# ScalarE's order of work in a patch tokenizer: the first-layer GELUs split around the second-layer GELUs

### What is the reference?

```python
x = (x - mean) / (1e-06 + std)
x = x / math.sqrt(P)
x = _conv2d(x, conv1_w, conv1_b)                 # 3 -> 64 channels
residual = x
x = _group_norm(x, gn1_g, gn1_b)
x = jax.nn.gelu(x, approximate=False)            # first-layer GELU
x = _conv2d(x, rconv1_w, rconv1_b)               # 64 -> 64 channels, 3x3
x = _group_norm(x, gn2_g, gn2_b)
x = jax.nn.gelu(x, approximate=False)            # second-layer GELU
x = _conv2d(x, rconv2_w, rconv2_b)
x = residual + x
x = _conv2d(x, proj_w, proj_b, stride=P, pad=0)
```

### What was edited?

The four first-layer GELUs of ScalarE's turn are split. Patches 2 and 3 stay at its head; patches 0 and 1 move behind the four second-layer GELUs, directly ahead of the cast `high1`, which reads all four. The instructions, their operands, their waits on semaphores and the other engines' programs stay as they are, but `gelu1` is called twice, so its two leading waits are issued twice.

```diff
-            def gelu1(m, s):
+            def gelu1(m, s, ks):
                 act.wait_ge(p_gn, m + 1)
                 need(act, p_img, m - 1)
-                for k in (2, 3, 0, 1):
+                for k in ks:
                     op = act.activation(g1[s][:, k, :], c1p[s][k // 2][:, (k % 2) * PIX:(k % 2) * PIX + PIX], ACT.Gelu,
                                         bias=gn[s][:, 1, 0, k:k + 1], scale=gn[s][:, 0, 0, k:k + 1])
                     if k % 2:
                         op.then_inc(p_g1, 1)
...
                 n = i * 2 * GO + u
                 if u + 2 < OCTS:
-                    gelu1(n + 2, u % 2)
+                    gelu1(n + 2, u % 2, (2, 3))
                 if 1 <= u <= OCTS:
                     gelu2(n - 1, (u - 1) % 2)
                 if u + 2 < OCTS:
+                    gelu1(n + 2, u % 2, (0, 1))
                     high1(n + 2, u % 2)
```

### What does the profiler show before the change?

One profiled execution on the slowest core, in us unless ns is written; L12 is line 12 of the kernel. 1 busy time (PEld: TensorE's weight loads), 2 busy tenths in 40 slices (PEclk: granted clock), 3 DMA queues, 4 the chain that ended last, 5 costly groups with the idle time before them and its releaser, 6 DMA issues. The chain is left out here.

```text
span 1555.0 us, 51185 instructions
## 1 busy us (share of the span) xinstructions
PE 1378.3 (89%) x20779; PEld 856.7 (55%) x20779; DVE 869.3 (56%) x2978; ACT 849.6 (55%) x1489; POOL 607.5 (39%) x311
## 2 busy tenths in 40 slices
PE   2999989989999899989998999999865488799995
PEld 1787755545555455545554555555644357466674
DVE  6555745555555555555555555655216635766765
ACT  5454436666776666657665767767312124435442
POOL 3000025666666666656665666666420000000000
PEclk9999989999999999999999999999976587799998
DMA  4757343434444434443443444443250010012100
GB/s 108 226 143 186 93 111 96 105 100 112 104 111 110 107 95 114 107 105 99 110 111 90 109 109 107 109 113 85 56 152 2 1 31 3 15 48 61 30 0 16
DMA packets 63483, 139.53 MB, mean 90 GB/s; under 512 B 13532, under 2 KB 20723, under 8 KB 63237
## 3 DMA queue, kind: packets, MB, share of 16 engines
q1 hardware_dynamic: 62132, 133.13, 33.0%
q10 hardware_dynamic: 1136, 3.31, 0.7%
HBM read 75.44 MB, written 10.48 MB: 55 GB/s over the span
## 5 line engine op out<-in xcount | busy, mean ns | idle before, releaser
L421 PE MATMUL bank<-imgs,r_h 64*64 64x450 f16 (+2 forms) x7056 | 408.2, 373 | 15.3 <-issue 11.0
L583 ACT ACTIVATE g<-bank,gn 128x256 f32<-128x256 f32 x392 | 189.4, 564 | 270.2 <-DVE gn L807 270.2
L871 POOL TENSOR_TENSOR vv<-vv,expo 128x8 f32<-128x8 f32 x101 | 165.4, 1637 | 414.1 <-DVE vv L794 414.1
L421 PEld LDWEIGHTS bank<-imgs,r_h 64*64 64x64 f16 x7056 | 192.4, 107 | 185.7 <-issue 62.1
L593 ACT ACTIVATE g2r<-bank,gn 128x256 f32<-128x256 f32 x392 | 250.2, 820 | 12.6 <-DMA g2s<-g2r 8.7
L877 POOL TENSOR_TENSOR imgs<-g,imgs 128x1024 f16<-128x1024 f32 x98 | 209.2, 2135 | 83.4 <-DVE gn L807 83.4
L438 PE MATMUL bank<-big,mid 128*64 128x384 f16 x1536 | 203.3, 328 | 21.8 <-ACT g2r L593 16.3
L883 POOL TENSOR_TENSOR mid<-g2s,mid 128x1024 f16<-128x1024 f32 x98 | 210.0, 2142 | 6.5 <-ACT mid L608 4.9
L767 DVE BATCH_NORM_STATS2 stat<-bank 128x6 f32<-128x256 f32 x392 | 139.4, 418 | 113.8 <-PE bank L421 113.7
L421 PE MATMUL bank<-imgs,r_l 64*64 64x480 f16 (+2 forms) x3528 | 202.9, 372 | 0.0
L442 PE MATMUL bank<-big,mid 128*64 128x192 f16 x1536 | 190.8, 246 | 0.0
(11 more groups left out here) (185 smaller groups left out, 1712.6 us busy)
## 6 DMA issues: line engine op xcount, KB each, us to landing
g2s<-g2r SPq DMA_DIRECT2D x392, 128.0 KB, 2.4
im<-x_dram SPq DMA_DIRECT2D x294, 134.7 KB
g<-in_proj SPq DMA_DIRECT2D x48, 256.0 KB, 4.3
w<-in_w SPq DMA_DIRECT2D x16, 576.0 KB, 5.2
z_dram<-g2s SPq DMA_DIRECT2D x96, 54.0 KB
mid<-z_dram SPq DMA_DIRECT2D x6, 864.0 KB, 10.4
x_dram<-big ACTq DMA_DIRECT2D x2, 1488.4 KB, 10.5
big<-in_x SPq DMA_DIRECT2D x3, 784.0 KB, 7.6
```

The costliest lines, as they stand in the source:

```text
L421: mm = pe.matmul(o[:, :, lo:hi, xl:xh], w[CH * r:CH * r + CH, t, :], img(s, part)[CH * r:CH * r + CH, 2 * h:2 * h + 2, lo + dy - 1:hi + dy ...
L583: op = act.activation(g1[s][:, k, :], c1p[s][k // 2][:, (k % 2) * PIX:(k % 2) * PIX + PIX], ACT.Gelu, bias=gn[s][:, 1, 0, k:k + 1], scale= ...
L871: pool.tensor_tensor(vv[:, 2], vv[:, 1], expo[:, 0:2 * QN].rearrange("p (l n) -> p l n", l=2), ALU.pow)\
```

### How fast was the old version?

| | before |
|---|---|
| median time, 3 runs | 1554.72 us (1553.11 to 1558.35) |
| profiled execution: time, span | 1556.76 us, 1555.0 us |
| TensorE matmuls busy | 1378.3 us (89%) |
| VectorE busy | 869.3 us (56%) |
| ScalarE busy | 849.6 us (55%) |
| GpSimd busy | 607.5 us (39%) |
| first-layer GELUs (L583), 392 | 189.4 us, mean 564 ns |
| second-layer GELUs (L593), 392 | 250.2 us, mean 820 ns |
| granted TensorE clock, 600 to 800 us | 0.99 |

### Did it help?

The changed kernel takes 1532.92 us (median of 5 runs, 1530.89 to 1536.21), against 1555.2 us for the kernel before (median of 5 runs).

What follows compares the result with a forecast made beforehand. TensorE was taken to bound the kernel where the change acts; of its waits, 15.5 + 4.2 = 19.7 us, about 15 us were counted as gain from 1555.2 us, giving 1540 us, between 1534 and 1549.

Steps and rivals of the forecast that it cites:

- TensorE's matmul waits ahead of the product's last pair: TensorE waiting for the second-layer GELUs: 15.5 us in 35 turns, at most 1.3 us each, all but a little counted as gain.
- 4.2 us of waits at the convolution: Three TensorE waits at the convolution, one 2.7 us long; little of their 4.2 us was counted as gain.
- each wait (0.44 us on average): Mean of TensorE's 35 waits for the second-layer GELUs; ordinary ones were to disappear, only the longest keeping some tenths.
- the 0.9 us of head start: On ScalarE, second-layer GELUs end 0.9 us sooner after `gn` is ready, with two first-layer GELUs no longer ahead.
- new waits of `conv1` for patches 2 and 3: Some gain may return as waits for this chain, with some 0.8 us of room; if half does, 1547 us.
- a later cast `high1`: Late `high1` and following casts delay the next turn's convolution 0.1 us in 98 turns, nothing won: 1564 us; slower, chance 0.03.

### Why was the prediction right in its mechanism and too small in its size?

**The mechanism held.** In every turn of the pipeline each engine works on its share of an octet, that is eight patches. The prediction said that TensorE bounds the octets, that it idles while the second-layer GELUs of ScalarE end, and that the new order ends them 0.9 us sooner without adding work. The trace shows the step from the first GELU of a turn to the second-layer ones fall from 1.81 to 0.91 us, and the kernel went from 1555.2 to 1532.92 us (ratio 0.9858, 0.9841 to 0.9875). The main cause is the earlier end of the second-layer GELUs, and nothing else in the new order that a run could tell: with that end put back by 0.9 us (two GELUs computed once more ahead of them), and patches 0 and 1 still read last, the kernel took 1556.1 us against 1556.63 us before (ratio 1.0001); with the old order but second-layer GELUs cut to 32 of 256 pixels, which take 1.23 us less, it took 1522.5 us (ratio 0.9784).

**The step that failed: the wait was sized by the matmuls' idle time.** The prediction took 15.5 us from TensorE's matmul waits ahead of the product's last pair, added 4.2 us of waits at the convolution, and counted 15 of these 19.7 us as gain. The 4.2 us did not move (4.7 us after), so the gain came from the first term, which was thus mis-sized: 15.5 us were written down and some 26 were there. Turns show it. An undisturbed turn takes 8.48 us, in both kernels, and 79 turns of the full pipeline stood 25.9 us above that before the change and 4.4 us after it: 21.5 us less. Before the change, two turns together took at least some 17.5 us (median 17.54), as 8.48 and 9.04 or as twice about 8.76. A turn of 9.04 us loses 0.56 us, but its matmul row shows some 0.37 us of idle time; a turn of 8.76 us loses 0.28 us, and mostly shows none. The records of successive matmuls overlap, and a short delay of the last pair stands there as busy time: in those 79 turns the matmuls' busy time fell by 7.4 us (680.1 to 672.7) with the same work in them. The gap ahead of the weight load was the better measure: at the last pair, from 350 to 1040 us, it fell from 27.5 to 6.3 us. The Trainium skill, on the page Perfetto Trace Analysis (Identifying the Most-Contended Engine), says that the busy share of the matmuls is not a good measure of how close TensorE is to its roofline, since they are pipelined, and names that of the weight loads as one of two better ones. The trace agrees: in the 79 turns the weight loads' busy time stayed as it was (371.0 and 372.0 us), while the matmuls' took in part of the wait.

**An ordinary wait does not simply vanish; a loop gets shorter until the next limit.** The prediction compared each wait (0.44 us on average) with the 0.9 us of head start and concluded that most would go. That came out, but the arithmetic behind it is another. By the waits in the program, the second convolution of an octet feeds the statistics, these feed the GELUs, and the GELUs free the banks for the convolution two turns later. So the loop spans two turns, and what is taken out of it is saved once in two turns, down to the 8.48 us that a turn takes even with the short GELUs, with no idle time on the matmuls' row. From 17.52 us to twice 8.48 = 16.96 us there were 0.56 us to win; the change took out 0.91 us. With one GELU moved instead of two, 0.45 us, the kernel won 19 us (14 to 23), more than half of the gain, and two turns took 17.11 us. The second GELU brought less: 6 of the 21.5 us in the ordinary turns.

**The costs that the prediction weighed did not appear.** It allowed for new waits of `conv1` for patches 2 and 3: in the matmul rows, such waits are 3.5 us before and 3.3 us after. It named a later cast `high1` as the strongest way to a slower kernel: the cast does start 0.18 us later after the first GELU (4.27 instead of 4.09 us), but its readers work a turn later, and TensorE's rows show a single wait for it, of 0.3 us, while the pipeline fills.

**What it did not foresee.** The second-layer GELUs, now earlier, sometimes reach their output buffer before the copy of the last octet has left it: ScalarE waits 7.8 us for that from 350 to 1040 us, against 0.2 us before, and 12 of the 16 gaps left ahead of TensorE's last pair follow such a wait. The most that the rows let one lay to this wait are the 4.4 us by which the ordinary turns still stand above 8.48 us each, and 1.5 us of gaps in two turns at jumps of the loop; no run isolates it. The rest of the 10 us by which the kernel with the short GELUs is faster still lies mostly in four long turns at jumps and at the start of the octets (49.8 us in all, against 56.0 us in the changed kernel and 57.0 us before), and what sets those stays open.

### What carries over to other kernels?

Size a wait of TensorE by the distance between the same instruction in successive turns, against the shortest turn in the trace, and by the gaps between weight loads; idle time of the matmul row was a lower bound here, where matmuls overlap. Before pricing a shorter step, find over how many turns its loop closes and what the next limit is: here 0.9 us were worth 0.28 us per turn, and half of the move brought some seven tenths of it in the ordinary turns. On an engine with room, what releases the bound engine goes first and what is needed a turn later goes behind it.

### What did the runs show of the hardware?

- A second-layer GELU cut from 256 to 32 elements per partition went from a step of 0.57 us (2.28 us for four) to 0.26 us (1.05 us for four). A straight line through the two gives an estimate of 0.22 us that does not depend on the length, some four tenths of the longer step. The four together were expected to be 1.0 us shorter and were 1.23 us shorter.
- Two turns of the pipeline before the change settled into either 8.48 and 9.04 us (from 347 us on) or twice about 8.76 us (8.77, 8.76, 8.78 and 8.72 from 634 us on) within one execution, with nearly the same sum of 17.5 us: the same loss can stand as one visible wait every second turn or as a hidden one in each.
